# Node products of 132 columns, biases added on VectorE, and reciprocals spread by transposes in a graph attention kernel

### Which function is being tuned?

```python
h = relu(layernorm(x))
x = x + L0_gnn_ref(h, ...)          # 3 rounds: gather, add edge features, relu, segment sum, two 128x128 linears
h = relu(layernorm(x))
# L1_gnn_ref(nfeats=h, efeats of 64, ...), H = 4 heads of 32
x_proj = (concat([nfeats[src], efeats], 1) @ W_proj_w.T + W_proj_b).reshape(-1, H, D)
e      = sum(x_proj * attn_vec, -1)
ex     = exp(e - segment_max(e, dst)[dst])
denom  = segment_sum(ex, dst)
h_neigh = segment_sum(x_proj * (ex / denom[dst])[:, :, None], dst)
h      = relu((h_neigh + nfeats) @ W_out_w.T + W_out_b)
x      = x + (layernorm(h) * ln_gamma + ln_beta)
```

### What does the change do?

In the node stage, each tile had four products: 128 columns of features, a one-row product that added the bias to them, 4 columns of logits, and a one-row product for their bias. Now `wnA` holds all 132 columns, and each tile has one product. Two tiles lie in a PSUM bank, and VectorE adds the bias, spread over the partitions, as it takes them out. In the last block the one-row bias products are gone in the same way. The reciprocals were transposed to four rows (4 partitions x 512), copied by ScalarE, and spread to 128 rows by a product with `selh`; now ScalarE widens them to rows of 128 words (`bN`) and TensorE transposes these. The statistics are taken chunk by chunk inside VectorE's loop, and ScalarE normalizes the tiles.

```diff
-        wnT = sb("wnT", [P, D])
+        wnA = sb("wnA", [P, DH])
         we2 = sb("we2", [P, 2, D])
         woT = sb("woT", [P, D])
-        bp = sb("bp", [1, D])
-        bo = sb("bo", [1, D])
+        bpb = sb("bpb", [P, DH])
+        bob = sb("bob", [P, D])
...
+            norm_terms(v, link, turn)
+            with v.Fori(0, NT // UN) as b:
+                for u in range(UN):
+                    t = b * UN + u
+                    nc.vector.tensor_scalar(dst3[:, bass.ds(t, 1), :].rearrange("p t d -> p (t d)"),
+                                            src3[:, bass.ds(t, 1), :].rearrange("p t d -> p (t d)"),
+                                            var[:, bass.ds(t, 1)], nmr[:, bass.ds(t, 1)],
+                                            ALU.mult, ALU.add).then_inc(s_lnn, 1)
+
+        def norm_terms(v, link, turn):
...
-                sp.dma_start(bp[:, :], bproj.unsqueeze(0)).then_inc(s_ld, 16)
-                sp.dma_start(bo[:, :], bout.unsqueeze(0)).then_inc(s_ld, 16)
+                sp.dma_start(bpb[:, 0:D], bproj.partition_broadcast(P)).then_inc(s_ld, 16)
+                sp.dma_start(bob[:, :], bout.partition_broadcast(P)).then_inc(s_ld, 16)
...
-                nc.tensor.matmul(tps[1][0:1, 4 * H:5 * H], bpc[:, :], asel[:, :],
+                nc.tensor.matmul(tps[1][:, 4 * H:5 * H], bpc[:, 0:1].to_broadcast([P, P]), asel[:, :],
...
+            def projected(c):
+
+                return nps[:, 2 + c % 2, :], wps[c % 2]
+
             def project2(pe, c):
 
                 o, w = chunks[c]
@@ -1327,15 +1333,8 @@
                 if c >= 2:
                     pe.wait_ge(s_q2, c - 1)
                 for t in range(w // P):
-                    nc.tensor.matmul(nps[:, 2 + c % 2, t * P:(t + 1) * P], acc[:, o + t * P:o + (t + 1) * P],
-                                     wnT[:, :], start=True, stop=False)
-                    nc.tensor.matmul(nps[:, 2 + c % 2, t * P:(t + 1) * P], ones[:, :], bp[:, :],
-                                     start=False, stop=True)
-
-                    nc.tensor.matmul(wps[c % 2][:, t * H:(t + 1) * H], acc[:, o + t * P:o + (t + 1) * P],
-                                     wna[:, :], start=True, stop=False)
-                    last = nc.tensor.matmul(wps[c % 2][:, t * H:(t + 1) * H], ones[:, :], bpa[:, :],
-                                            start=False, stop=True)
+                    last = nc.tensor.matmul(projected(c)[t // 2][:, t % 2 * DH:(t % 2 + 1) * DH],
+                                            acc[:, o + t * P:o + (t + 1) * P], wnA[:, :], start=True, stop=True)
                 last.then_inc(s_p2, 1)
 
             @block.tensor
@@ -1374,10 +1373,14 @@
                 for c, (o, w) in enumerate(chunks):
                     v.wait_ge(s_p2, c + 1)
                     t0, t1 = o // P, (o + w) // P
-                    nc.vector.tensor_copy(zX[:, t0:t1, D:DH], wps[c % 2][:, 0:(t1 - t0) * H].rearrange(
-                        "p (t h) -> p t h", h=H))
-                    nc.vector.tensor_copy(zX[:, t0:t1, 0:D], nps[:, 2 + c % 2, 0:w].rearrange(
-                        "p (t d) -> p t d", d=D)).then_inc(s_q2, 1)
+                    for bank in projected(c):
+                        n = min(2, t1 - t0)
+                        if n > 0:
+                            last = nc.vector.tensor_tensor(zX[:, t0:t0 + n, :],
+                                                           bank[:, 0:n * DH].rearrange("p (t c) -> p t c", c=DH),
+                                                           bpb[:, :].unsqueeze(1).to_broadcast([P, n, DH]), ALU.add)
+                        t0 = t0 + n
+                    last.then_inc(s_q2, 1)
...
@@ -1998,22 +2001,21 @@
                 o, w = chunks[c]
                 pe.wait_ge(s_v6, c + 1)
                 if c >= 2:
-                    pe.wait_ge(s_h6, c - 1)
+                    pe.wait_ge(s_r6, c - 1)
                 for t in range(w // P):
-                    nc.tensor.matmul(wps[c % 2][:, t * P:(t + 1) * P], num[:, o + t * P:o + (t + 1) * P],
-                                     woT[:, :], start=True, stop=False)
-                    last = nc.tensor.matmul(wps[c % 2][:, t * P:(t + 1) * P], ones[:, :], bo[:, :],
-                                            start=False, stop=True)
+                    last = nc.tensor.matmul(wps[c % 2][:, t * P:(t + 1) * P], num[:, o + t * P:o + (t + 1) * P],
+                                            woT[:, :], start=True, stop=True)
                 last.then_inc(s_p6, 1)
 
             def spread(pe, c):
 
                 o, w = chunks[c]
                 pe.wait_ge(s_i6, c + 1)
-                if c >= 2:
-                    pe.wait_ge(s_f6, c - 1)
-                nc.tensor.matmul(nps[:, 2 + c % 2, 0:w], selh[:, :], den[0:H, o:o + w],
-                                 start=True, stop=True).then_inc(s_d6, 1)
+                if c >= NB:
+                    pe.wait_ge(s_f6, c - NB + 1)
+                for t in range(w // P):
+                    last = nc.tensor.transpose(nps[:, c % NB, t * P:(t + 1) * P], bN[:, o // P + t, :], ident[:, :])
+                last.then_inc(s_d6, 1)
 
             @block.tensor
             def _(pe):
@@ -2022,21 +2024,11 @@
                                                ident[0:H, 0:H])
                 last.then_inc(s_k6, 1)
                 pe.wait_ge(s_q6, 2)
-                for c, (o, w) in enumerate(chunks):
-                    if c >= 2:
-                        pe.wait_ge(s_i6, c - 1)
-                    for t in range(w // P):
-                        last = nc.tensor.transpose(nps[0:H, c % 2, t * P:(t + 1) * P],
-                                                   rec[:, (o // P + t) * H:(o // P + t + 1) * H], ident[:, :])
-                    last.then_inc(s_j6, 1)
-                    if c >= 1:
-                        spread(pe, c - 1)
+                for c in range(CH + 2):
+                    if c < CH:
+                        spread(pe, c)
                     if c >= 2:
                         project(pe, c - 2)
-                spread(pe, CH - 1)
-                if CH >= 2:
-                    project(pe, CH - 2)
-                project(pe, CH - 1)
 
             @block.gpsimd
             def _(p):
@@ -2052,15 +2044,28 @@
                 nc.vector.tensor_scalar(rec[:, :], tps[0][:, 0:NT * H], 1.0e-30, None, ALU.max).then_inc(s_q6, 1)
                 v.wait_ge(s_q6, 1)
                 nc.vector.reciprocal(rec[:, :], rec[:, :]).then_inc(s_q6, 1)
-                for c, (o, w) in enumerate(chunks):
-                    v.wait_ge(s_d6, c + 1)
-                    nc.vector.tensor_tensor(num[:, o:o + w], num[:, o:o + w], nps[:, 2 + c % 2, 0:w],
-                                            ALU.mult).then_inc(s_f6, 1)
-                    v.wait_ge(s_f6, c + 1)
-                    nc.vector.tensor_tensor(num[:, o:o + w], num[:, o:o + w], acc[:, o:o + w],
-                                            ALU.add).then_inc(s_v6, 1)
-                v.wait_ge(s_h6, CH)
-                layer_norm(v, link, 2, aN, bN)
+                for c in range(CH + 3):
+                    if c < CH:
+                        o, w = chunks[c]
+                        v.wait_ge(s_d6, c + 1)
+                        nc.vector.tensor_tensor(num[:, o:o + w], num[:, o:o + w], nps[:, c % NB, 0:w],
+                                                ALU.mult).then_inc(s_f6, 1)
+                        v.wait_ge(s_f6, c + 1)
+                        nc.vector.tensor_tensor(num[:, o:o + w], num[:, o:o + w], acc[:, o:o + w],
+                                                ALU.add).then_inc(s_v6, 1)
+                    if 2 <= c < CH + 2:
+                        o, w = chunks[c - 2]
+                        v.wait_ge(s_p6, c - 1)
+                        nc.vector.tensor_tensor(aN[:, o // P:(o + w) // P, :],
+                                                wps[c % 2][:, 0:w].rearrange("p (t d) -> p t d", d=D),
+                                                bob[:, :].unsqueeze(1).to_broadcast([P, w // P, D]),
+                                                ALU.add).then_inc(s_r6, 1)
+                    if c >= 3:
+                        o, w = chunks[c - 3]
+                        v.wait_ge(s_h6, c - 2)
+                        for t in range(o // P, (o + w) // P):
+                            nc.vector.bn_stats(lnst[:, t, :], aN[:, t, :])
+                norm_terms(v, link, 2)
                 v.wait_ge(s_b6, 1)
                 for c, (o, w) in enumerate(chunks):
                     t0, t1 = o // P, (o + w) // P
@@ -2074,20 +2079,20 @@
 
             @block.scalar
             def _(a):
-                def rows6(c):
-                    o, w = chunks[c]
-                    a.wait_ge(s_p6, c + 1)
-                    nc.scalar.activation(acc[:, o:o + w], wps[c % 2][:, 0:w], ACT.Relu).then_inc(s_h6, 1)
-
+                a.wait_ge(s_q6, 2)
                 for c, (o, w) in enumerate(chunks):
```

(26 more changed lines are left out.)

### Where does the old version spend its time?

How to read it: one execution, slowest core, us unless ns; L and a number is a source line. 1 busy time by engine, 2 the same in 40 slices (tenths; PEclk the granted TensorE clock), 3 DMA queues, 4 the chain that set the end, 5 groups by cost and what they waited for, 6 DMA issues and landing times. The chain is left out here.

```text
span 6984.3 us, 125037 instructions
## 1 busy us (share of the span) xinstructions
PE 5249.7 (75%) x43071; PEld 4733.0 (68%) x43072; DVE 4077.3 (58%) x8551; ACT 1922.8 (28%) x3180; POOL 4412.3 (63%) x4309
## 2 busy tenths in 40 slices
PE   1555655565565699999799998878888888888886
PEld 1555555555455598989689897667777777777773
DVE  5555655555565577777777777334444444444444
ACT  1444444444444533333433333000000000000000
POOL 3677777777777255555255553077777777777740
PEclk8777777777777799999999999556777767676765
DMA  7666666666666377777577775133333333333311
GB/s 169 213 230 235 216 232 233 223 230 227 233 219 212 139 262 265 261 268 256 182 266 258 272 257 190 48 82 81 80 81 80 80 80 80 78 82 80 80 45 34
DMA packets 672349, 1194.06 MB, mean 171 GB/s; under 512 B 215765, under 2 KB 469459, under 8 KB 658855
## 3 DMA queue, kind: packets, MB, share of 16 engines
q1 hardware_dynamic: 444626, 836.53, 34.5%
q0 software_dynamic: 137216, 285.72, 14.2%
q10 hardware_dynamic: 90324, 69.76, 3.2%
HBM read 920.20 MB, written 271.41 MB: 171 GB/s over the span
## 5 line engine op out<-in xcount | busy, mean ns | idle before, releaser
L759 POOL DMA_INDIRECT work<-table,idx x1584 | 1526.5, 964 | 1133.2 <-DVE idx L880 473.8
L1559 POOL DMA_INDIRECT work<-table,idx x1616 | 1683.7, 1042 | 720.3 <-issue 513.8
L1093 PE MATMUL wps<-work 128*128 128x136 f32 x10404 | 1624.7, 302 | 206.6 <-ACT work L951 192.7
L848 DVE TENSOR_TENSOR work<-nps,ring 128x544 f32<-128x544 f32 (+1 forms) x1326 | 941.6, 710 | 1126.5 <-PE wps L1093 1068.2
L1093 PEld LDWEIGHTS wps<-work 128*128 128x128 f32 x10404 | 1394.4, 202 | 278.4 <-ACT work L951 228.5
L749 POOL DMA_INDIRECT slots_d<-xden x1088 | 1184.4, 1089 | 368.8 <-issue 323.8
L951 ACT ACTIVATE work<-work 128x512 f32<-128x512 f32 (+1 forms) x1326 | 822.0, 620 | 1627.3 <-DVE work L852 1550.1
L852 DVE TENSOR_TENSOR work<-nps,ring 128x512 f32<-128x512 f32 (+1 forms) x1326 | 895.8, 676 | 53.0 <-PE nps L1082 50.4
L1643 DVE TENSOR_TENSOR ring<-nps,work 128x1024 f32<-128x1024 f32 x202 | 247.3, 1224 | 987.3 <-DMA work<-table,idx 987.0
L1581 PE MATMUL nps<-we,work 128*128 128x256 f32 x1616 | 683.3, 518 | 136.6 <-ACT work L1780 136.6
L1082 PE MATMUL nps<-zall,xden 128*128 128x128 bf16 (+1 forms) x10404 | 727.3, 219 | 11.5 <-DVE zall L893 11.5
(11 more groups left out here) (265 smaller groups left out, 5794.3 us busy)
## 6 DMA issues: line engine op xcount, KB each, us to landing
ring<-slots_d SPq DMA_DIRECT2D x102, 3315.0 KB, 12.8
work<-in_edge_attr SPq DMA_DIRECT2D x195, 512.0 KB
xden<-in_edge_attr SPq DMA_DIRECT2D x136, 512.0 KB
slots_d<-xden SPq DMA_DIRECT2D x68, 994.5 KB
onehot_d<-work ACTq DMA_DIRECT2D x408, 128.0 KB
work<-in_edge_attr SPq DMA_DIRECT2D x201, 256.0 KB, 2.8
work<-table,idx POOLq DMA_INDIRECT x3200
slots_d<-xden SPq DMA_DIRECT2D x68, 663.0 KB
```

What stands on the lines that cost most here:

```text
L759: nc.gpsimd.indirect_dma_start(gx[:, s, j * D:(j + 1) * D], None, table, bass.IndirectOffsetOnAxis(ap=idx[:, s, j:j + 1], axis=0),).then_i ...
L848: nc.vector.tensor_tensor(edst[:, i, 0:n, :], iotap.unsqueeze(1).to_broadcast([P, n, SW]), slotted[:, par, q * QT:q * QT + n, D:D + 1].to_ ...
L1093: last = nc.tensor.matmul(wps[par][:, 0:SW], emsg[:, i, t * D:(t + 1) * D], edst[:, i, t, :], start=(q == 0 and t == 0), stop=(q == QUADS ...
L1559: nc.gpsimd.indirect_dma_start(gx[:, s, j * DH:(j + 1) * DH], None, table2, bass.IndirectOffsetOnAxis(ap=idx[:, s, j:j + 1], axis=0)).then ...
```

### How long did it take before?

| what | value |
|---|---|
| time, median of three runs | 6982.89 us |
| profiled execution, its own time / its span | 6986.11 us / 6984.3 us |
| TensorE busy, over the span | 5249.7 us (75%) |
| GpSimd busy, over the span | 4412.3 us (63%) |
| VectorE busy, over the span | 4077.3 us (58%) |
| node stage: TensorE's first transpose of normalized rows to its last product (L1357, L1330) | 4397.1 to 4526.3 us |
| of it, 4440 to 4500 us: TensorE busy, VectorE busy, granted clock | 60.00, 4.63 us, 0.50 |
| edge stage: gathers (L1559) begun in each 60 us from 4540 to 5380 us | 43 to 48 |
| granted clock in those stretches | 0.50 to 0.83 |
| last block: TensorE's first instruction to its last | 6807.1 to 6931.6 us |
| of it, 6850 to 6925 us: TensorE busy, granted clock | 75.00 us, 0.50 |
| VectorE, last block: 128x512 product with PSUM (L2057), mean | 686 ns |
| VectorE, last block: statistics of a tile (L313), 49 of them | 294 ns mean, 12.2 us busy |
| VectorE, last block: normalizing a tile (L330), 49 of them | 340 ns mean, 13.2 us busy |
| VectorE, last block: gamma and residual, 128x512 each (L2068, L2072) | 683 and 692 ns, 16.5 us busy in twelve pairs |
| ScalarE, last block: relu of 128x512 and of 128x128 (L2080) | 584 and 278 ns |

### What was predicted before the run?

TensorE was taken to bound both changed stretches at a clock of 0.50. Savings of 79 us in the node stage and 51 + 24 = 75 us in the last block sum to 154 us: 6829 us, range 6814 to 6852 us.

### What happened to the run time?

Faster: a run takes 2.6% less time than it did.

The changed kernel takes 6798.60 us, the median of four runs (6784.05 to 6808.96), against 6981.93 us for the kernel before (6980.34 to 6983.9). The ratio is 0.9736, with a 95% interval of 0.9721 to 0.9752.

What follows compares the result with a forecast made beforehand.

Steps and rivals of the forecast that it cites:

- TensorE bounds both stretches: Node stage (4397 to 4527 us) and last block (6831 to 6932 us): TensorE busy without a gap at clock 0.50.
- The node stage saves 79 us: Node stage: a tile costs 0.97 instead of 2.70 us, saving 85 us over 49 tiles, less 6 us given back.
- the price of a product of 132 columns: Node stage: the one product left per tile was estimated at 0.74 us, making a tile 0.97 us.
- The wait for VectorE's normalizations: Node stage: VectorE empties no bank before its 49 normalizations are done, giving back an estimated 6 us.
- The last block saves 51 us up to TensorE's last product: Last block: 12.25 chunks take at most 47 us, plus 3 us of stalls; TensorE ends near 6880 instead of 6932 us.
- The 3.8 us a chunk for TensorE: Last block: four transposes and four products cost 0.93 + 2.89 = 3.8 us a chunk, instead of 8.7 us.
- VectorE's share: Last block: three operations of 0.69 us and four statistics, about 3.1 us a chunk, nearly fill TensorE's time.
- VectorE's addition beside GpSimd's long one: Start of the last block: VectorE's first addition still lasts until 6831 us beside GpSimd's long one.
- The part behind it saves 24 us: Behind TensorE's end: statistics (12 us) and normalizing (13 us) leave VectorE's path, about 1 us of fill is added.
- The edge stage moves along: Edge stage: it starts 45 to 48 gathers per 60 us at clocks 0.50 and 0.77 alike, so stays unchanged.
- The way to a slower kernel, slower gathers: Stage of 1616 gathers: each 0.1 us longer returns 162 us, about 6991 us; chance of slower 0.02.

### Why was the prediction wrong?

The kernel became 183 us faster (6981.93 to 6798.60 us), where 154 us were forecast with a range that ended at 169 us. The direction was right, and so was the bound: TensorE held up both stages, and taking products away shortened them. What the remaining products cost was wrong. The forecast left them their pace and their clock, and both changed.

**The main cause.** In the kernel before, one-row bias products alternated with products of 128 rows. TensorE loads one operand, the weights, before each product. At each change of rows behind a product of 128 columns the next weight load came 0.22 us late (0.24 us behind 132 columns), so that a product took 0.72 us where one between full neighbours takes 0.44 us; and the granted clock stayed at 0.50 (1.2 GHz) for both stages. When only the one-row products of the kernel before were replaced by products over all 128 rows, with none taken out, it took 6877.1 us instead of 6990.7 us: 114 us less, 97 us of them in the two stages, where the whole change gives 195 us. When one-row bias products were put back into the changed kernel, it took 6879.1 us, 80 us more than the changed one, and both stages were at 0.50 again; they lasted 87 us longer, where as many products over all rows made them 9.5 us longer, with the clock at 1.00. With the one-row products in a block ahead of the full ones, the clock rose to 1.00 as well. So the end of the alternation, and what it did to pace and clock, is about half of the gain.

The runs also divide up the rest, one profiled execution each. The node stage took 136.3 us before, 98.5 us with full rows for one row, 62.2 us with the bias products gone and the logits still apart, and 37.1 us with the logits in the same product and the clock at 1.00. The last block took 177.2 us before, 117.8 us with full rows for one row, 87.9 us with the bias products gone and VectorE's and ScalarE's work at the end shared out anew, and 81.7 us with the new spread as well.

**TensorE bounds both stretches: right before the change, half right after it.** In the node stage it still does, at 1.34 us a chunk in the steady part. In the last block VectorE took over, with 2.69 us a chunk.

**The node stage saves 79 us: it saved 99 us (136.3 to 37.1 us).** The step that failed is the price of a product of 132 columns. The forecast took 0.74 us from the 0.72 us of a product that stood between one-row products. It measured 0.44 us at a clock of 0.50, and 0.22 us once the clock was at 1.00, so a tile cost 1.34 / 4 = 0.34 us instead of 0.97 us. The forecast kept the clock at 0.50 as if it belonged to the stage; it followed from the products that the change took out or joined. The wait for VectorE's normalizations was foreseen at 6 us and was 8 us.

**One product instead of four: worth more than its share of time.** With the bias products gone but the 4 logit columns as a product of their own, the node stage stayed at a clock of 0.50 and took 62.2 us, not 37.1 us. In the kernel before with full rows for one row, which also had products of 4 columns, the node stage stayed at 0.50 too. Taking the logits into the same product was thus needed here for the clock to rise, which the forecast did not see.

**The last block saves 51 us up to TensorE's last product: it saved 72 us** (124.5 us before, from 6807.1 to 6931.6 us; some 52.5 us after, from 6725.5 to about 6778 us). The 3.8 us a chunk for TensorE failed for the same reason, 0.72 us a product: at a clock of 1.00 four products and the step to the next transposes took 0.97 us. VectorE's share, put at 3.1 us, was 2.69 us, and sets the pace: the three operations take 1.9 us in a row instead of 2.07 us, and the statistics of four tiles 0.78 us instead of 1.0 us. VectorE's addition beside GpSimd's long one took 13.27 us against 12.39 us before, as foreseen. The new spread did little by itself: the old one, put back with the logits apart, left the last block at 87.9 us against 81.7 us, with the clock at 1.00.

**The part behind it saves 24 us: the size came out.** It went from 52.7 us to some 29 us. But its pace is now ScalarE's, 0.385 us from tile to tile (6783.0 to 6801.5 us for 48 steps), or 1.54 us a chunk, and not VectorE's gamma and residual at 0.68 + 0.69 = 1.4 us a chunk. The forecast did not name ScalarE.

**The edge stage moves along: right,** 2273.7 us before and 2271.6 us after. The way to a slower kernel, slower gathers, did not come.

**What is not settled.** The first layer's code is the same, and yet in the profiles the node stage's first transpose came at 4397.1 us before and at 4416.8 us after; in five variants that were run, which all load the spread biases, at 4405.6 to 4424.0 us. About 3 us of this is there by the first gather (219.7 and 222.9 us); the rest builds up over the first round in small steps. The kernel before also varied by itself, from 6970.9 to 7003.9 us over 21 runs on three other chips. No profile of before on those chips was taken, so whether the loads cause the shift was not shown. Without the shift, that execution would have been up to 20 us shorter.

Two sentences of the Trainium skill bear on the cause, both from its page TensorE: Matmul & The Clock Gate. The section Step-by-step: what each phase is for says that the time of a weight load goes by its columns and not by its rows. The runs agree: where one row and 128 alternated, the two loads of a product lasted 0.50 us in either case, and what alternation added was 0.24 us ahead of them. In Part 3 of the page, a line of the section The mechanism says that a weight load overlaps running matmuls only when the row groups differ. Here loads overlapped where all products used the same 128 rows (both busy 5.00 of 5.00 us), and came 0.24 us late where one row and 128 alternated; the measurement decides.

### What carries over to other kernels?

A bias added by a one-row product between full products cost more here than the product itself (87 us in the two stages, against 9.5 us for full-row products of the same number): it made the weight loads of its neighbours late, and the clock stayed at half speed. Add it on the engine that empties PSUM, or at least keep products with the same number of rows together. And do not price what remains after a change by its present time and clock: ask first which of the products that go has set them, and which engine bounds the stage when TensorE runs twice as fast.

### What did the runs show of the hardware?

- A TensorE that counts as busy in all of a stretch can stand at a granted clock of 0.50 for some 128 us (kernel before, 4398.6 to 4526.3 us). Seen at 0.50 throughout: one-row and full products in turn (weight loads busy 6.92 of 10.00 us), and products of 128 and of 4 columns in turn (weight loads busy 10.00 of 10.00 us). Seen to rise to 1.00: products of 132 columns beside transposes, the same with full-row bias products between them or with one-row products in a block, and a 4-row product of 512 columns in each chunk. What sets the first group apart from the second was not tested.
- The clock rose while TensorE was busy, outlasted its work for a while and fell again: in the changed kernel it was 0.50 up to 4423 us, 0.99 in the next microsecond, in which TensorE finished its transposes, 1.00 from 4424 to 4426 us with TensorE idle, and 0.50 from 4427 us on.
- When the rows change from one to 128 or from 128 to one at a clock of 0.50, the weight load behind a product of 132 columns comes 0.24 us late. At 1.00 a change cost 0.20 us in all. Behind a product of 4 columns no idle time shows ahead of the load, yet the two narrow products of a tile took 1.03 us with rows that changed and 0.71 us with equal rows. Where the rows stay the same, no delay was seen.
